# The experts' first-layer weights: their lower parts subtracted on GpSimd in place of VectorE

**Profiler page.** One profiled execution on the slowest core, in us unless ns is written; L12 is line 12 of the kernel. 1 busy time (PEld: TensorE's weight loads), 2 busy tenths in 40 slices (PEclk: granted clock), 3 DMA queues, 4 the chain that ended last, 5 costly groups with the idle time before them and its releaser, 6 DMA issues.

```text
span 333.7 us, 4957 instructions; the slowest of 8 cores (327.7 to 333.7 us)
## 1 busy us (share of the span) xinstructions
PE 281.8 (84%) x1740; PEld 217.5 (65%) x1740; DVE 224.9 (67%) x421; ACT 185.5 (56%) x388; POOL 89.2 (27%) x71
## 2 busy tenths in 40 slices
PE   3697486754778997997899999799999999999994
PEld 2475143321256875786657867578767889889992
DVE  2635999999799999999722263587435628743783
ACT  1128755793348447624754243768567955748760
POOL 0151356554637754550510021100005003000000
PEclk9989689999595997958957999979999999959997
DMA  7921689845534444500000000000074200047401
GB/s 187 297 97 35 215 217 176 256 104 85 73 59 72 93 71 168 161 7 0 2 0 2 0 1 2 0 2 0 3 186 146 71 3 2 0 77 221 130 4 26
DMA packets 11893, 27.11 MB, mean 81 GB/s; under 512 B 1936, under 2 KB 4164, under 8 KB 11868
## 3 DMA queue, kind: packets, MB, share of 16 engines
q1 hardware_dynamic: 11656, 26.67, 31.7%
q10 hardware_dynamic: 212, 0.12, 0.1%
HBM read 26.27 MB, written 0.51 MB: 80 GB/s over the span
## 4 chain that ended last, share of the span: by engine, by line
PE 46%; DVE 24%; issue 13%; DMA 7%; ACT 5%; POOL 3%; SPq 1%; DVEq 0%; POOLq 0%; ACTq 0%
DVE ring L1304 10%; PE P L603 7%; DVE P L1296 5%; PE P L611 4%; PE P L612 4%; PE P L698 3%; PE P L851 2%; DMA pT<-in_patches 2%; DMA bc_early<-state_rows 2%; DMA cb<-comb_rows 2%; PE P L866 2%; PE P L852 2%; PE P L853 2%; PE P L854 2%; DVE mf L1361 2%
## 5 line engine op out<-in xcount | busy, mean ns | idle before, releaser
L1304 DVE TENSOR_TENSOR_SCAN ring<-abar,P 128x852 f32<-128x852 f32 x32 | 61.7, 1927 | 0.9
L877 ACT ACTIVATE abar<-dt,negA 128x282 f32<-128x282 f32 x96 | 42.6, 520 | 20.1 <-DVE ring L1304 14.8
L698 PE MATMUL P<-ring,ident 128*128 128x384 f32 (+1 forms) x64 | 31.4, 621 | 19.3 <-POOL ring L1466 19.3
L1466 POOL TENSOR_TENSOR ring<-ring,bc_early 128x846 f32<-128x846 f32 x16 | 29.2, 1828 | 33.3 <-DVE P L1296 33.3
L698 PEld LDWEIGHTS P<-ring,ident 128*128 128x128 f32 x64 | 12.7, 217 | 35.9 <-POOL ring L1466 29.6
L1466 POOL TENSOR_TENSOR ring<-ring,bc 128x846 f32<-128x846 f32 x16 | 29.2, 1828 | 22.2 <-DVE P L1296 22.2
L877 ACT ACTIVATE ge<-P,vec 128x282 f32<-128x282 f32 x48 | 24.3, 506 | 17.6 <-PE P L855 17.5
L1242 DVE TENSOR_TENSOR ge_lo<-ge,ge_hi 128x282 fp32r<-128x282 f32 x48 | 19.9, 446 | 9.7 <-ACT ge_hi L877 9.4
L1439 POOL TENSOR_TENSOR sm<-sm,half 128x6 f32<-128x6 f32 (+1 forms) x8 | 9.9, 1234 | 58.6 <-DVE sm L1106 44.5
L877 ACT ACTIVATE ge_hi<-P,vec 128x282 fp32r<-128x282 f32 x48 | 24.4, 508 | 0.0
L1296 DVE TENSOR_TENSOR P<-zu,bc 128x846 f32<-128x846 f32 x16 | 17.3, 1082 | 1.4
(11 more groups left out here) (219 smaller groups left out, 723.9 us busy)
## 6 DMA issues: line engine op xcount, KB each, us to landing
ew<-in_ew SPq DMA_DIRECT2D x6, 768.0 KB, 6.0
bc_early<-state_rows SPq DMA_DIRECT2D x16, 282.0 KB, 5.9
bc<-state_rows SPq DMA_DIRECT2D x16, 282.0 KB, 5.3
ew<-in_ew SPq DMA_DIRECT2D x6, 576.0 KB, 5.5
cb<-comb_rows SPq DMA_DIRECT2D x2, 564.0 KB, 5.8
w_mw<-in_mw SPq DMA_DIRECT2D x1, 768.0 KB
pT<-in_cw SPq DMA_DIRECT2D x2, 288.0 KB, 3.9
w_mw<-in_mw SPq DMA_DIRECT2D x1, 576.0 KB
```

Of the source, the lines that this page charges most:

```text
L698: last = mm(P[:, bank + i, 0:MD * GB * (cols.stop - cols.start)], ident[:, :], h[:, :, cols], start=(k == 0), stop=(k == S - 1))
L877: return nc.scalar.activation(out_, in_, func, **kw)
L1304: T.tensor_tensor_scan(ring[:, j % NRING, :], abar[:, j % NABAR, :], bx_in_psum(), 0.0, ALU.mult, ALU.add).then_inc(s_h.sem, 1)
L1466: Q.tensor_tensor(v, v, b_or_c(j, 1), ALU.mult).then_inc(s_hc.sem, 1)
```

**Timings so far.**

- runs: 351.71 us median of 3 (334.5 to 354.91)
- profiled execution: 335.44 us, span of its slowest core 333.7 us
- PE (TensorE) busy: 281.8 us, 84%
- DVE (VectorE) busy: 224.9 us, 67%
- ACT (ScalarE) busy: 185.5 us, 56%
- POOL (GpSimd) busy: 89.2 us, 27%
- mean granted TensorE clock, slowest core: 0.903

**Reference program.**

```python
xm = _ln(x, ln2_g, ln2_b)
logits = xm @ gate_w.T + gate_b
topv, topi = jax.lax.top_k(logits, TOPK)
gates = jax.nn.softmax(topv, axis=-1)
onehot = jax.nn.one_hot(topi, NEXP, dtype=x.dtype)
comb = jnp.einsum('bnk,bnke->bne', gates, onehot)
moe_out = jnp.zeros_like(x)
for e in range(NEXP):
    he = jax.nn.gelu(xm @ exp_w1[e] + exp_b1[e], approximate=False)
    oe = he @ exp_w2[e] + exp_b2[e]
    moe_out = moe_out + comb[..., e:e + 1] * oe
return x + moe_out
```

**Modification.** The unit `w1` leaves VectorE's order and enters GpSimd's, with the same operands, the same wait and the same signal. In GpSimd's order the six units stand between and behind the norms, bias and residual additions.

```diff
@@ -183,14 +183,14 @@
         "A.bx A.rec A.bx A.rec A.bx A.rec A.bx A.rec A.bx A.rec B.dtend A.bx A.rec B.bx B.rec B.bx A.y B.rec B.bx "
         "B.rec A.norm B.bx B.rec B.bx B.rec B.bx B.rec A.gu B.bx A.gu B.rec B.bx A.gu*2 B.rec B.bx B.rec B.bx "
         "A.norm B.rec A.scale B.bx B.rec B.bx B.rec B.bx A.qp B.rec B.bx A.qp*2 B.rec B.bx B.rec B.bx B.rec A.S*8 "
-        "B.y B.x1 A.pl B.wout*3 A.w1*2 A.pl B.norm B.scale A.sum*2 A.x3 B.gu*4 A.ow*3 B.dn*3 A.w2 B.norm A.w2 "
+        "B.y B.x1 A.pl B.wout*3 A.pl B.norm B.scale A.sum*2 A.x3 B.gu*4 A.ow*3 B.dn*3 A.w2 B.norm A.w2 "
         "B.scale B.qp*2 A.m2*3 A.norm B.qp A.scale B.S*2 A.xs B.S*2 A.gl B.S*2 A.gl*4 B.pl A.gl*2 B.S*2 A.gl "
-        "A.gate A.top B.pl A.cbt B.sum A.ev B.x3 A.gl*2 B.sum A.gl*2 B.ow*3 A.w1 A.ev A.gl*3 A.w1 A.w2*2 B.m2*3 "
+        "A.gate A.top B.pl A.cbt B.sum A.ev B.x3 A.gl*2 B.sum A.gl*2 B.ow*3 A.ev A.gl*3 A.w2*2 B.m2*3 "
         "A.gl*2 B.norm A.gl*5 B.scale A.ev A.gl*2 B.xs B.gate A.ev B.top A.bk B.cbt B.gl*4 A.bk B.gl A.bk B.gl*4 "
-        "B.ev B.gl*3 B.w1*2 B.w2 B.gl*6 B.w2 B.gl B.ev B.gl*5 B.ev*2 B.bk*3"),
+        "B.ev B.gl*3 B.w2 B.gl*6 B.w2 B.gl B.ev B.gl*5 B.ev*2 B.bk*3"),
     POOL_: in_order(
-        "A.norm B.norm A.acc A.hc*16 B.hc*2 A.norm B.hc*3 A.h0w B.hc*4 A.norm B.hc*7 B.h0w B.norm*2 A.x5 A.norm "
-        "B.x5 A.h1x B.h1x B.norm")}
+        "A.norm B.norm A.acc A.hc*16 B.hc*2 A.norm B.hc*3 A.h0w B.hc*4 A.norm B.hc*7 B.h0w B.norm A.w1 B.norm A.w1 A.x5 A.norm "
+        "B.x5 A.h1x A.w1*2 B.h1x B.norm B.w1*2")}
 PLACES = place_banks()
 
 
@@ -1248,11 +1248,6 @@
                     T.tensor_tensor(hi[:, :, E:256], w2[:, :, 128:E], hi[:, :, 128:E].bitcast(F32), ALU.subtract)
                     T.tensor_tensor(second_lo[k % 2][:, :, 0:128], w2[:, :, 0:128], hi[:, :, 0:128].bitcast(F32), ALU.subtract
                                     ).then_inc(s_w2lo.sem, 1)
-                elif kind == "w1":
-
-                    dve.wait_ge(s_whi.sem, NEXP * g + k + 1)
-                    T.tensor_tensor(first_lo[k % 2][:, :, :], expert(k)[0], first_hi[k % 2][:, :, :].bitcast(F32), ALU.subtract
-                                    ).then_inc(s_wlo.sem, 1)
                 elif kind == "z":
                     dve.wait_ge(s_tanh.sem, s_tanh.at(g, k + 1))
                     v = zu[g][:, k, :]
@@ -1473,6 +1468,11 @@
                             ins = Q.tensor_scalar(by_block(acc[g][:, m, :], t), own(zu[g][:, m, :], t), V("dsk", m), None,
                                                   ALU.mult)
                         ins.then_inc(s_acc0[g].sem, 1)
+                elif kind == "w1":
+
+                    pool.wait_ge(s_whi.sem, NEXP * g + k + 1)
+                    Q.tensor_tensor(first_lo[k % 2][:, :, :], expert(k)[0], first_hi[k % 2][:, :, :].bitcast(F32), ALU.subtract
+                                    ).then_inc(s_wlo.sem, 1)
                 elif kind == "x5":
                     if g == 0:
                         pool.wait_ge(s_load["attn"].sem, 16 * len(LOADS["attn"]))
```

**Forecast.** TensorE was taken to set the time from the experts' stage of the first group on; +3.7 +2.0 -0.5 +0.5, about 6 us of 334 (1.7%), put on the median of 351.71 gave 357.5 us, range 340 to 363.

**Effect.** New time over old: 1.0582, so slower.

The changed kernel took 355.12 us (median of 4 runs, 353.69 to 362.67). Beside the kernel before on the same chip the ratio is 1.0582, with a 95% interval of 1.0551 to 1.0613: slower by 5.8%, some 19.5 us. Two of the four runs of the kernel before (351.71 and 354.91 us) and one of the changed kernel (362.67) were in a slower state of the chip, so every ratio in this document, and the loss in microseconds worked out from it, compares the fast runs alone (here 334.5 and 335.5 with 353.69, 354.23 and 356.01 us), while the time beside it is the median of all runs. The profiled execution took 354.23 us; the span of its slowest core is 352.4 us in place of 333.7.

What follows compares the result with a forecast made beforehand.

Steps and rivals of the forecast that it cites:

- The third lower part: Third moved subtraction, behind bias and residual additions in GpSimd's order: ends near 260.9, so TensorE loses about 3.7 us.
- One subtraction: Cost of one moved subtraction of 1536 elements on GpSimd: about 3.1 us, estimated from instructions over 846 and 192 elements.
- The second subtraction: Behind the roots on GpSimd, it starts just when VectorE begins the scaling that TensorE's transpose needs: about 2 us added.
- The fourth and the last two: Moved subtractions said to have slack, since TensorE reaches those weights microseconds later.
- blocking of VectorE's small subtractions: Short VectorE subtractions held up beside the fourth and last two moved ones: may add some 0.5 us.
- A fall of TensorE's clock: Behind the new gaps of TensorE: could add to the sum of about 6 us; no size given.
- The first subtraction: VectorE free 3.4 us earlier at 161.6, but needed exponentials wait behind ScalarE's rounding until 166.40: at most 0.5 us gained.

**Why the prediction was wrong.**

**The main cause.** In these traces a GpSimd instruction that reads SBUF does not run together with a VectorE instruction that reads two SBUF tiles, or with a scaling from SBUF to SBUF: whichever starts first keeps the other waiting until it ends. The change turned six VectorE instructions of 1.74 us into GpSimd instructions of 3.4 to 3.7 us, and for four of the six TensorE soon needed what came late. Behind the second and the last two that was a VectorE result which GpSimd had held up; behind the third it was the lower part itself, ready late at the end of GpSimd's queue (5.5 us with this one alone moved). With three unread GpSimd subtractions added, and nothing moved, the kernel already lost 9.1 us; with the moved ones cut into pieces of 256 columns the loss fell from 19.5 to 10.6 us. The small VectorE subtractions that make the lower part of each activation (`ge_lo`, 0.45 us each) took up to 3.73 us beside whole GpSimd subtractions and 1.02 us at most beside the pieces. The Trainium skill, "SBUF — State Buffer", section "Who interferes with whom", says that the pair of ports which the two engines share is an exclusive lock, held by the first to start for its whole instruction while the other fully blocks; these times agree.

**Point by point.** The forecast was slower by 1.7%, about 6 us; measured were 5.8%, some 19.5. The forecast time of 357.5 us came out near the measured 355.12, and inside the range of 340 to 363, by luck: it was added to a median of 351.71 us, while the ratio of 5.8% stands on 335 us.

1. *The third lower part would hold TensorE up 3.7 us, as it comes behind two additions on GpSimd.* Right: 4.59 us of waiting in place of 0.57, 4.0 more. With this subtraction alone on GpSimd the kernel lost 5.5 us, though, since the wait is followed by slow matmuls (point 5).

2. *One subtraction should take about 3.1 us on GpSimd.* It took 3.41 us without competition and 3.66 with it. The estimate drew a line through instructions of 192 and 846 elements, and was 0.3 us short. The Trainium skill, "GPSIMD Engine Reference", section "Elementwise — side-by-side cycle accounting", has GpSimd at 1.96 times VectorE's time for an addition of this type; 3.41 over 1.74 is the same ratio.

3. *The second subtraction would exclude VectorE's scaling and cost about 2 us.* The mechanism was right, the size was not: the three scalings took 4.59 us for 1.76, TensorE waited 3.12 us for the first in place of 0.37, and from the start of the scaling to the experts' first product the median core took 4.5 us more: 2.8 of waiting, and some 1.7 of slow clock behind it (point 5). One unread subtraction of 2.74 us at the same place, with none of the six moved, cost 4.0 us there.

4. *The fourth and the last two have slack, and blocking of VectorE's small subtractions adds some 0.5 us.* This is the step that failed most. The slack was reckoned for the lower parts, and in the changed kernel TensorE indeed never waited for those of the last two; but the exclusion that point 3 used was priced at 0.5 us here. The second layer's products need a `ge_lo` each, these read two SBUF tiles, and two GpSimd instructions back to back (7.1 us) stood against them: two second-layer products took 5.5 us in place of 1.3, and the stage behind them 5.5 in place of 3.5 (median core), 6.3 us in all. With only the last two subtractions on GpSimd the kernel lost 6.5 us (3.7 on the median core); there TensorE waited for a lower part itself on one core of eight, for 2.1 us. For the fourth the forecast held: it stretched a `ge_lo` to 3.73 us, but TensorE did not wait, and the stage of 47.2 us that it stands in takes 46.9 with the third alone moved, so at most 0.3 us is its share.

5. *A fall of TensorE's clock "could add to that"*, but had no term in the sum. It came behind each of the three gaps. Granted clock and busy times of windows in the changed kernel, behind the root's gap and behind the third lower part on its slowest core, and behind group B's gap on core 0; then the same places before; last, the changed kernel with its subtractions in pieces, behind the root, where TensorE had waited 0.43 us only:

```profile
202.00:206.00 4.00, 3.59 (x14) 3.09 (x15) 1.08 (x2) 1.06 (x2) 1.53 (x3) 0.63 0.02 4
264.30:268.30 4.00, 3.93 (x15) 3.60 (x16) 0.00 (x0) 1.77 (x4) 0.00 (x0) 0.57 0.00 0
322.50:326.50 4.00, 4.00 (x19) 4.00 (x18) 0.90 (x2) 0.81 (x2) 0.00 (x0) 0.50 0.25 45
...
201.00:205.00 4.00, 3.86 (x23) 3.37 (x22) 0.19 (x1) 1.28 (x3) 0.08 (x1) 1.00 0.00 0
257.00:261.00 4.00, 3.84 (x26) 3.68 (x27) 0.02 (x2) 2.85 (x7) 2.12 (x4) 1.00 0.00 0
309.00:315.00 6.00, 6.00 (x46) 5.83 (x46) 5.18 (x7) 4.38 (x8) 0.00 (x0) 1.00 0.52 156
...
202.00:206.00 4.00, 3.11 (x19) 2.43 (x19) 1.76 (x3) 1.56 (x3) 4.00 (x7) 1.00 0.00 0
```

   In each the columns are the window, its length, the busy time of PE, PEld, DVE, ACT and POOL, then the clock: 0.50 to 0.63 of full speed for 1.00, so all or mostly the 1.2 GHz level, after TensorE had stood still for 3.1 us, for 4.6 us, and for 1.5 and 2.7 us one soon after the other. A matmul of 282 columns is recorded with 0.44 us for 0.29. The two units behind the third lower part took 1.6 us more, the stage behind group B's gap 2.1 us more; from the first transpose behind the root's gap to the experts' first product it was 21.90 us for 20.25, some 1.7 more. These three make 5.4 us.

6. *The first subtraction off VectorE gains at most 0.5 us.* No gain shows: VectorE began the scaling at the root at 199.1 us with all six moved and at 198.8 before (medians). The cores spread from 196.4 to 201.4 us there, so a gain of half a microsecond would not be seen, and no kernel had the first one alone moved.

The sum by stages on the median core: 4.7 us up to the experts' first product, 5.6 at the third part and the two units behind it, 6.3 at the last two, 1.3 in the long stage between (1.0 of it comes with the third alone moved); its span grew by 17.7 us. What was moved off VectorE, 10.5 us, bought nothing that shows: VectorE ended up busy for 229.9 us in place of 224.9, and on the slowest core TensorE's waits of 3.1 us at the root and 3.2 at the last two are waits for VectorE.

**What to carry to other kernels.**

Before work goes from VectorE to GpSimd, list the VectorE instructions that can start within the length of the moved one, and ask which read two SBUF tiles or scale from SBUF to SBUF: each can be held up for the whole GpSimd instruction, and the price is that of the engine that waits for it, not of VectorE. Slack must be reckoned for these neighbours as well as for the moved result. An idle gap of a few microseconds on TensorE cost another 1.6 to 2.1 us here, so a sum that has the gap alone is too small; where such work must stand on GpSimd, short pieces let VectorE in between, at the price of a later end.

**What the runs showed of the hardware beyond that.**

Cutting helps VectorE and costs GpSimd. With the six subtractions in pieces of 256 columns, the three scalings that had lasted 4.59 us took 2.16: each ended 0.1 us behind one GpSimd piece of 0.73 us, so the engines took turns by instruction. Twelve such pieces beside VectorE's longer subtractions took 9.98 us, where twelve times 0.73 are 8.8 and two whole instructions took 7.1; one piece that came second to a VectorE subtraction of 768 elements took 1.45 us.

In the profiled execution of the changed kernel cores 6 and 7 ran from 273 us on at a granted clock of 0.81, neither of the two levels, apart from stretches at 0.5. Core 6's TensorE was busy all through the window below; cores 0 and 2 show 1.00 in this stage. Core 6, then core 0:

```profile
331.00:342.00 11.00, 11.00 (x78) 11.00 (x77) 7.32 (x16) 7.88 (x19) 0.00 (x0) 0.81 0.01 3
...
331.00:342.00 11.00, 10.19 (x78) 9.95 (x77) 8.08 (x16) 5.80 (x15) 0.00 (x0) 1.00 0.01 3
```

The long stage behind the third lower part took 51.2 and 51.3 us on them, 47.2 on the median core. Whether the change brought this on is open: no experiment aimed at it, and in the four other kernels (unread subtractions, pieces, the third alone, the last two alone) that stage took no more than 47.0 us on any core.
